# Attention row sums: the last partial sum goes through GpSimd in six of eight jobs of a pair, and TensorE sums it with one product

### What does this kernel compute?

```python
scores = jnp.einsum('bhqd,bhkd->bhqk', q_full, k_full) * scale
scores = jnp.where(causal[None, None], scores, jnp.finfo(scores.dtype).min)
probs = jax.nn.softmax(scores, axis=-1)
attn = jnp.einsum('bhqk,bhkd->bhqd', probs, v)
```

### What does the change do?

A job is `whole` when the next job has `j > 0` (also across pairs): six of the eight jobs of a pair, five in the last pair. In a whole job the last fold too is added by GpSimd, so that `sumb` holds the full sum, and TensorE needs one product instead of two; event "L" and what hangs on it (inverse, normalising, the store of the output) come four units behind the job's last instead of two. Jobs ahead of a `j == 0` job (4 units) stay as they were. The slots of the K and V parts avoid the new place of "L" instead of the old one.

```diff
 def attention_units(NP):
...
+            n = JOB_ORDER.index((hh, j)) + 1
+            whole = n < len(JOB_ORDER) and JOB_ORDER[n][1] > 0 or n == len(JOB_ORDER) and P + 1 < NP
+            last = len(units) + len(order) - 1
+            jobs.append(dict(T=T, P=P, hh=hh, j=j, first=len(units), last=last, whole=whole,
+                             sum_at=last + (4 if whole else 2)))
...
 def side_schedule(units, jobs, NP, NK, NV):
...
-        busy = [jb["last"] + k for jb in jobs for k in (2,)]
+        busy = [jb["sum_at"] for jb in jobs]
...
-        slots.setdefault(jb["last"] + 2, []).append((("L", jb["T"], 0), 0))
+        slots.setdefault(jb["sum_at"], []).append((("L", jb["T"], 0), 0))
...
-            own[0]["role"], own[-2]["role"], own[-1]["role"] = "first", "sum", "last"
-            jb["sum"], jb["tail"] = own[-2], own[-1]
+            own[0]["role"] = "first"
+            if jb["whole"]:
+                own[-1]["role"] = "sum"
+                jb["sum"] = own[-1]
+            else:
+                own[-2]["role"], own[-1]["role"] = "sum", "last"
+                jb["sum"], jb["tail"] = own[-2], own[-1]
...
             def side(ev, part):
...
+                    e.wait_ge(sAp, jobs[T]["sum"]["pool_no"])
+                    if jobs[T]["whole"]:
+                        e.matmul(a[:, 0:512], ones_b[:], sumb[:, (T % 2) * 512:(T % 2 + 1) * 512],
+                                 start=True, stop=True).then_inc(sLmm, 1)
+                        return
...
 (SyncE)
-            unit_job = {jb["last"]: jb for jb in jobs}
+            unit_job = {jb["sum_at"] + 2: jb for jb in jobs}
...
-                if s - 4 not in unit_job:
+                if s not in unit_job:
...
-                jb = unit_job[s - 4]
+                jb = unit_job[s]
```

More of the change, by code:

```diff
@@ L69, in attention_units @@
             T = len(jobs)
-            jobs.append(dict(T=T, P=P, hh=hh, j=j, first=len(units), last=len(units) + len(order) - 1))
+            n = JOB_ORDER.index((hh, j)) + 1
[3 more added lines that the diff above has]
+                             sum_at=last + (4 if whole else 2)))
             for k, m in enumerate(order):
@@ L645, in side @@
                     T = P
+                    e.wait_ge(sAp, jobs[T]["sum"]["pool_no"])
[3 more added lines that the diff above has]
+                        return
                     last, c = jobs[T]["tail"], jobs[T]["tail"]["c"]
                     h = (last["i"] % HR) * 512
-                    e.wait_ge(sAp, jobs[T]["sum"]["pool_no"])
                     e.wait_ge(sAd, last["no"])
```

### What does the profiler show before the change?

One profiled execution on the slowest core, in us unless ns is written; L12 is line 12 of the kernel. 1 busy time (PEld: TensorE's weight loads), 2 busy tenths in 40 slices (PEclk: granted clock), 3 DMA queues, 4 the chain that ended last, 5 costly groups with the idle time before them and its releaser, 6 DMA issues.

```text
span 3965.4 us, 62096 instructions; the slowest of 8 cores (3945.6 to 3965.4 us)
## 1 busy us (share of the span) xinstructions
PE 3822.9 (96%) x19280; PEld 1812.3 (46%) x19280; DVE 2569.7 (65%) x4036; ACT 1295.1 (33%) x1746; POOL 1536.3 (39%) x962
## 2 busy tenths in 40 slices
PE   6998998999999899999999999999999999999998
PEld 3444354555555344444444444444444444444443
DVE  4324667777777544677777777777777766666665
ACT  3323116888889823222222222222222200000000
POOL 0000213444443400444444444444444376644660
PEclk9999999999999999999999999999999999999999
DMA  9364314766211655433333333333333377676665
GB/s 227 106 154 133 88 63 91 123 120 125 61 34 33 131 160 184 113 83 86 85 87 80 80 80 80 80 81 84 86 81 80 91 263 243 224 262 224 236 216 177
DMA packets 204267, 499.31 MB, mean 126 GB/s; under 512 B 46512, under 2 KB 139824, under 8 KB 164528
## 3 DMA queue, kind: packets, MB, share of 16 engines
q1 hardware_dynamic: 155744, 294.78, 22.6%
q0 software_dynamic: 23760, 160.70, 21.5%
q10 hardware_dynamic: 24448, 39.85, 3.2%
HBM read 499.74 MB, written 148.90 MB: 164 GB/s over the span
## 4 chain that ended last, share of the span: by engine, by line
PE 86%; DVE 4%; ACT 4%; issue 3%; DMA 3%; DVEq 0%; ACTq 0%; POOL 0%; SPq 0%; POOLq 0%
PE psW L773 19%; PE bank L773 15%; PE psW L839 10%; PE bank L839 7%; PE psW L590 6%; PE stg L773 5%; PE psW L706 4%; PE psW L744 4%; PE psW L670 4%; PE bank L687 3%; ACT pring L1294 3%; PE stg L839 2%; PE bank L744 2%; DMA kodd<-kst 1%; DMA xring<-x 1%
## 5 line engine op out<-in xcount | busy, mean ns | idle before, releaser
L1294 ACT ACTIVATE pring<-psW,bnd 128x1024 bf16<-128x1024 f32 (+3 forms) x640 | 603.3, 982 | 64.9 <-PE psW L670 22.4
L1498 POOL TENSOR_TENSOR wsumu<-rawu 128x1024 bf16<-128x1024 bf16 x160 | 372.6, 2344 | 386.5 <-PE bank L773 198.0
L1498 POOL TENSOR_TENSOR wsumg<-rawg 128x1024 bf16<-128x1024 bf16 x160 | 337.0, 2121 | 404.4 <-PE psW L773 190.6
L1455 POOL TENSOR_TENSOR accf<-accf,hsum 128x512 f32<-128x512 f32 (+3 forms) x256 | 230.4, 900 | 384.2 <-DVE hsum L990 376.0
L687 PE MATMUL bank<-pring,vbuf 128*128 128x512 bf16 (+3 forms) x1280 | 339.8, 347 | 0.0
L773 PE MATMUL psW<-xs,wsumg 128*128 128x512 bf16 x1280 | 291.9, 379 | 0.2 <-issue 0.2
L773 PE MATMUL psW<-xs,wsumu 128*128 128x512 bf16 x1280 | 291.9, 379 | 0.0
L839 PE MATMUL psW<-wq,gop 128*128 128x512 bf16 x1280 | 282.8, 379 | 0.0
L1206 DVE TENSOR_TENSOR yacc<-psW,yacc 128x512 f32<-128x512 f32 x256 | 170.7, 688 | 101.7 <-PE psW L839 101.4
L773 PE MATMUL bank<-xs,wsumg 128*128 128x512 bf16 x1024 | 234.2, 379 | 0.1
L969 DVE TENSOR_TENSOR tpair<-pring 128x1024 bf16<-128x1024 bf16 x192 | 167.6, 873 | 82.5 <-ACT pring L1294 81.6
(11 more groups left out here) (250 smaller groups left out, 6660.5 us busy)
## 6 DMA issues: line engine op xcount, KB each, us to landing
gop<-gated_sc SPq DMA_DIRECT2D x112, 1024.0 KB, 6.2
gated_sc<-gsum SPq DMA_DIRECT2D x64, 896.0 KB, 6.5
xring<-x SPq DMA_DIRECT2D x32, 1024.0 KB, 8.6
wdb_sc<-wd POOLq DMA_DIRECT2D x32, 1024.0 KB, 11.4
rawg<-wg POOLq DMA_DIRECT2D x32, 1024.0 KB, 8.0
rawu<-wu POOLq DMA_DIRECT2D x32, 1024.0 KB, 8.5
xres<-x SPq DMA_DIRECT2D x16, 1024.0 KB, 5.4
x_sc<-xres SPq DMA_DIRECT2D x16, 1024.0 KB, 6.0
```

Of the source, the lines that this page charges most:

```text
L1294: e.activation(out=two(pring, (u % PR) * 1024 + c, 512 - c), in_=two(psW, (u % 2) * 1024 + c, 512 - c), func=AF.Exp, bias=bnd[:, col:col + ...
L1455: e.tensor_tensor(out=out[:, o + c:o + 512], in0=accf[:, o + c:o + 512], in1=hsum[:, h + c:h + 512], op=ALU.add).then_inc(sAp, 1)
L1498: e.tensor_tensor(out=wsum[mat][:, k * 1024:(k + 1) * 1024], in0=r[:, a * 1024:(a + 1) * 1024], in1=r[:, b * 1024:(b + 1) * 1024], op=op). ...
```

### How long did it take before?

| what | us |
|---|---|
| time, median of 3 (lowest) | 3962.25 (3962.02) |
| profiled execution, its own time | 3966.9 |
| its span, slowest core (core 5) | 3965.4 |
| spans of the 8 cores | 3945.6 to 3965.4 |
| TensorE busy | 3822.9 (96%) |
| VectorE, ScalarE, GpSimd busy | 2569.7, 1295.1, 1536.3 |
| attention units, about | 627 to 1380 of the span |

### Faster or slower?

The edit hardly moved the run time (+0.47%).

| | before | after |
|---|---|---|
| undisturbed runs, us | 3962.0 to 3965.7 | 3978.3 to 3985.8 |
| ratio, 95% interval | | 1.0047, 1.0035 to 1.006 |
| profiled execution, its own time | 3966.9 | 3978.3 |
| mean span of the 8 cores | 3954.1 | 3973.6 |
| attention, first to last exponential, mean of 8 cores | 748.3 | 767.7 |

The account below looks back on a forecast made before the run. It took TensorE to bound attention's first seven pairs: 5.9 and 0.7 us saved make 6.6, counted as about 5.5 because TensorE partly waits for ScalarE. So 3962.2 - 5.5 = about 3957 us, range 3949 to 3965.

Parts of the forecast that it names:

- TensorE sets the pace of the first seven pairs: Attention stage: TensorE is the limiting engine there, busy 93.4 of 100 us against ScalarE's 87.8.
- The saved product: Attention, 47 jobs: one TensorE product less each, 6.6 us in seven pairs, counted as about 5.5 us.
- the 0.21 us of pace: Attention, TensorE: distance of starts saved by dropping a product of 512 columns, in 28 jobs 5.9 us.
- it would buy nothing in that pair: Last pair of attention: ScalarE busy 73.6 of 80 us against TensorE's 67.4, so a product less gains nothing.
- nothing changes in the other stages: Stages outside attention: nothing else of them changes, so they add no term to the forecast.
- GpSimd was judged rightly for four units: Attention: 47 more GpSimd additions, 54 us, fit its free time; TensorE's one 2.4 us wait for its sum may go.
- The strongest way to the other side: Attention: TensorE waits for output bank or shared PSUM tile, 0.4 us in each of 47 jobs, 19 us, giving 3976 us.

### Why was the prediction wrong?

The prediction was 3957 us (3949 to 3965), a gain of 5.5 us. The kernel became slower by 0.47% (0.35 to 0.6), about 19 us.

**The main cause, stated outright:** the delay of the sum from two to four units re-lays work that two engines share. ScalarE's inverse of the softmax sums (1.2 us) moves by two units, and the pieces that TensorE makes of the next pair's keys and values ("parts", 49 in a pair, about 0.43 us each), which keep off the sum's slot, are spread anew: 30 of the 49 move by one slot. Before, two parts a long job fell where ScalarE was at the inverse or catching up from it, 12 in a pair, and none in a job's first two units, whose parts hold up the short exponentials on the causal diagonal; after, it is 9 and 9.

In the fifth of a pair's eight jobs the loss is 0.82 us, all in its first seven units. The three parts there cost 0.18 us before and 0.75 after, against the same units in the last pair, which has no parts; the other 0.26 us come with the later sum and inverse alone. For the pair as a whole, 2.6 us longer, an estimate gives the same proportion: with the sum delayed and the parts in their old slots it is 1.8 us longer, of which about 1 us is a collision of a part and the sum in one slot. That leaves 0.8 us to the delay itself and 1.8 us to the parts' new slots.

Two runs show that the parts' slots alone can do this. With the sum left in its old place, and the parts kept off one more slot, a pair takes 96.6 us instead of 94.5, and the kernel is at 1.0042 of the time before (1.002 to 1.0063). With these same slots in the changed kernel, a pair falls from 97.1 to 95.7 us and the ratio from 1.0047 to 1.0018 (1.0007 to 1.0029).

**That TensorE sets the pace of the first seven pairs** was the step that failed first. It was read from shares over 100 us (93.4 against ScalarE's 87.8). Unit by unit the two engines take turns: from a job's ninth unit on, the interval is mostly 1.15 to 1.30 us with a part (TensorE's) and 1.01 to 1.05 without (ScalarE's), and the one with the inverse, 2.23 us, is ScalarE's. Both engines are busy as long as before in a pair that is 2.6 us longer (TensorE 94.4% before, 91.9% after; ScalarE 89.9% and 87.1%), and TensorE's waits for exponentials went from 16.5 to 40.2 us on one core.

**The saved product, 5.5 us,** was mis-sized: it brought nothing that can be measured. With the delay and both products a pair takes 97.1 us, with the delay and one product 97.1 us. Without the delay, where GpSimd is nearly on time, one product less is worth 0.22 to 0.23 us in two jobs of the last pair, near the 0.21 us of pace that the sum counted, though the prediction said that it would buy nothing in that pair.

**That nothing changes in the other stages** held: the attention stage grew by 19.4 us in the mean of the cores, their spans by 19.4 us. Within the attention stage the sum had no term for the new slots of the parts, nor for the inverse's new place, and that is where the 2.6 us a pair are.

**GpSimd was judged rightly for four units, and not asked about for two.** At four units TensorE waited for its sum once, 0.3 us on one core. At two units, with one product, it waited 15.1 us in 15 places, and a pair took 95.4 us.

**The strongest way to the other side** was put at 0.4 us in each of 47 jobs, 19 us on top of the predicted 3957, so 3976 us. The changed kernel took 3978 to 3986. The 0.4 us was a guess, not read from anything, and its nearness to the measured 19.4 us over 47 jobs (0.41 us) is luck, though it named the shifted parts. Its mechanism, TensorE waiting for the output bank or for a shared PSUM tile, isn't it: there is no wait for the bank, and the waits for VectorE's reads of the tiles sum to 11.5 us before and 12.9 us after on core 0. The range ended at 3965 us and left this side almost no room.

**The later sum and inverse by themselves are the second part, and small.** In the last pair, where no parts of keys and values are made, every kernel with the delay takes 86.1 us against 85.5. With the parts held in one and the same other set of slots, the sum and inverse at four units with one product are even 1.0 us a pair faster than at two units with two (95.7 against 96.6). In the changed kernel, four full units ahead of the diagonal ones instead of two brought the inverse back among short exponentials (1.86 us with it, then 0.78), and the pair still took 96.5 us. So the inverse's place doesn't carry the loss. Nor do GpSimd's additions: the kernel with the delay and GpSimd's old work has all of it.

What stays open: the two shares depend on each other. The delay costs 0.8 us a pair with the old slots by the estimate above, and gains 1.0 us, with one product for two, with the other set. The two counts of parts (9 in the first units, 9 covered by the inverse) don't give the size. The new slots with the sum in its old place were not run, and no run separates the inverse's place from that of the normalising and the store, which moved with it.

### What carries over to other kernels?

When two engines are both over 85% busy, a busy share doesn't say which one a product less will help; take the intervals of the loop unit by unit and see which engine ends each. A stretch of the same program without the side work, like the last pair here, shows what each piece of side work costs at its place. Work that is spread over slots by a formula is part of the tuning: reserving one more slot moved 18 of 49 pieces by one or two slots, and cost 2.1 us in 94.5 with no work added. So when an event moves, keep the side work's slots fixed in one trial and the event fixed in another, before judging the idea itself.

### What did the runs show of the hardware?

VectorE's first fold of a job, f32 from bf16, takes 0.69 us in all 48 places before (691 to 694 ns on one core). In the kernel with one product at two units it took twice that in a place where GpSimd's sum of the job ahead was running; VectorE's row, then GpSimd's:

```profile
1125.74 1.39 DVE L1003 TENSOR_TENSOR accf<-tpair 128x512 f32<-128x512 bf16 x1 [0.17 <-DVE tpair L982]
...
1125.38 1.21 POOL L1468 TENSOR_TENSOR sumb<-accf,hsum 128x512 bf16<-128x512 f32 x1 [1.23 <-DVE hsum L1003]
```

It ends 0.54 us after GpSimd's end at 1126.59, a little less than the 0.69 us that it takes alone, as if it had got going only then. The Trainium skill, "SBUF — State Buffer", Who interferes with whom, says that a VectorE instruction with two SBUF inputs contends with a GpSimd instruction that reads SBUF, and that the later one blocks until the first has finished; this trace agrees (0.69 against 1.39 us). The changed kernel has such places too (up to 1.46 us on core 0). It is no part of the main cause: VectorE's busy time rose by 8 us over the whole span (2569.7 to 2577.9), and the kernel with the delay and GpSimd's old work has the whole loss.
